# Kept statistics of a normalised context, and reordered VectorE work, in a chain of eight transformer stages

## What was changed

The context normalised in ca is stored to DRAM (`z_dram`), and ded loads it from there and neither takes statistics of the context nor normalises it; TensorE transposes it as loaded. The mean and variance of each context row from ca are kept, turned into the reciprocal root mean square once in dff, and rms uses those. The mean and reciprocal deviation of `x` from dff are kept, and dsa uses those. In rms the residual add of the batch before runs at the end of turn 1 instead of the start of turn 2, and the context is normalised in turn 2, behind two score evictions, instead of at the end of turn 1. In ca and xl the copy of turned probabilities is issued ahead of the first context job's lower half.

```diff
+        self.as_loaded = name in ("ded", "xl")
+        self.norms_context = name in ("ca", "rms")
...
             def ctx_in(s, bb, first):
                 if not first:
-                    if s.norm == "raw":
+                    if s.as_loaded:
                         j = s.index["C", 1]
-                        wait(sp, s, f"job_ready{j % s.nj}", bb - 1, j // s.nj + 1)
+                        wait(sp, s, f"job_ready{s.bank(('C', 1))}", bb - 1, j // s.nj + 1)
                     else:
                         wait(sp, s, "c_ready", bb - 1, 1)
-                sp.dma_start(cin[0:CW, :, :], io["ctx_1024"][bass.ds(bb, 1)].rearrange(
+                source = z_dram if s.name == "ded" else io["ctx_1024"]
+                sp.dma_start(cin[0:CW, :, :], source[bass.ds(bb, 1)].rearrange(
                     "b (c p) d -> p (b c) d", p=CW)).then_inc(sems["ctx_in"], 16)
+            def z_out(bb):
+                wait(sp, ca, "c_ready", bb, 1)
+                sp.dma_start(z_dram[bass.ds(bb, 1)].rearrange("b (c p) d -> p (b c) d", p=CW), cz[0:CW, :, :]).then_inc(s_zout, 16)
...
             with sp.Fori(1, B - 1) as b:
                 ctx_in(ca, b + 1, False)
+                z_out(b)
...
             def power(s, bb):
-                rows_, n = (S, GB if s.kind == "feed" else 1) if s.kind == "feed" or s.self_kv else (CW, 1 + NC)
+                if s.name == "dsa":
+                    return
+                rows_, n = (CW, 1 + NC) if s.name == "ca" else (S, GB if s.kind == "feed" else 1)
...
+                    if s.name == "dff" and isinstance(g, int) and g == 0:
+                        pool.wait_ge(s_csq, 2)
+                        nc.gpsimd.tensor_tensor(crs[0:CW, :], csq[0:CW, :], half[0:CW, 0:1].to_broadcast([CW, B * NC]),
+                                                ALU.pow).then_inc(s_crs, 1)
...
             def stats(s, bb, part):
-                if s.norm == "raw":
+                if s.norm == "raw" or s.name == "dsa":
                     return
-                n = 1 if s.self_kv else 1 + NC
-                rows_ = S if s.self_kv else CW
+                n = 1 + NC if s.name == "ca" else 1
+                rows_ = CW if s.name == "ca" else S
...
+                    if s.name == "ca":
+                        copy(cmv[0:CW, bass.ds(bb * NC, NC), :], mv[0:CW, 1:1 + NC, :]).then_inc(s_ckept, 1)
+            def kept_now(s, bb):
+                if s.name == "dsa":
+                    if isinstance(bb, int) and bb == 0:
+                        dve.wait_ge(s_xkept, 2 * G)
+                    copy(now[0:S, 0:2].unsqueeze(1), xkept[0:S, bass.ds(bb, 1), :]).then_inc(sems["now"], 1)
+                if s.name == "rms":
+                    if isinstance(bb, int) and bb == 0:
+                        dve.wait_ge(s_crs, 1)
+                    copy(now[0:CW, 0:NC], crs[0:CW, bass.ds(bb * NC, NC)]).then_inc(sems["now"], 1)
             def normed(s, bb, part):
+                if part and not s.norms_context:
+                    return
...
+                elif s.name == "ca":
+                    if not (isinstance(bb, int) and bb == 0):
+                        dve.wait_ge(s_zout, 16 * bb)
                     for c in range(NC):
                         last = norm(cz[0:CW, c, :], cin[0:CW, c, :], CW, 1 + c)
+                    last.then_inc(sems["c_ready"], 1)
+                elif s.name == "rms":
+                    wait(dve, s, "ctx_in", bb, 16)
+                    wait(dve, s, "now", bb, 1)
+                    for c in range(NC):
+                        last = nc.vector.tensor_scalar(cz[0:CW, c, :], cin[0:CW, c, :], now[0:CW, c:c + 1], None, ALU.mult)
                     last.then_inc(sems["c_ready"], 1)
...
# VectorE's turn in the stages of 16 wide heads
-                        if before and n == s.lag_v:
+                        if before and n == s.lag_v and s.name != "rms":
                             final(*before)
...
+                        if upcoming and n == 2 and s.name == "rms":
+                            normed(*upcoming, 1)
+                            key_column(*upcoming)
                         jobs(s, b, upcoming, n, 0)
...
                         if upcoming and n == 0:
+                            kept_now(*upcoming)
                             stats(*upcoming, 0)
...
+                        if before and n == s.lag_v - 1 and s.name == "rms":
+                            final(*before)
                         if not s.self_kv:
                             recip_four(s, b, n)
-                        if upcoming and n == 1:
+                        if upcoming and n == 1 and s.name != "rms":
                             normed(*upcoming, 1)
-                            key_column(*upcoming)
...
# VectorE's turn in the stages of 64 wide heads
                         for job in jobs[:1]:
-                            if job[0].on_dve(job[2]):
+                            if job[0].on_dve(job[2]) and job[2][0] != "C":
                                 evac(*job)
                         if due_t := behind(s, b, before, i, LAG_T):
                             probs_out(*due_t)
+                        for job in jobs[:1]:
+                            if job[0].on_dve(job[2]) and job[2][0] == "C":
+                                evac(*job)
...
# feed_normed
+                if s.name == "dff":
+                    copy(xkept[0:S, bass.ds(g * GB, GB), 0], mv[0:S, 0:GB, 0]).then_inc(s_xkept, 1)
+                    copy(xkept[0:S, bass.ds(g * GB, GB), 1], rst[0:S, 0:GB]).then_inc(s_xkept, 1)
# start of dff
+                    nc.vector.tensor_tensor(csq[0:CW, :], cmv[0:CW, :, 0], cmv[0:CW, :, 0], ALU.mult).then_inc(s_csq, 1)
+                    dve.wait_ge(s_csq, 1)
+                    nc.vector.scalar_tensor_tensor(out=csq[0:CW, :], in0=csq[0:CW, :], scalar=1e-6, in1=cmv[0:CW, :, 1],
+                                                   op0=ALU.add, op1=ALU.add).then_inc(s_csq, 1)
```

More of the change, by code:

```diff
@@ L199, in counts @@
                 c |= dict(maxed=H, exped=H, normed=H, turned=H, turned_out_v=H // 2, turned_out_a=H // 2)
-        if self.norm != "raw":
+        if self.norm != "raw" and self.name != "dsa":
             c |= dict(stats=1, aggr=1, var=1, rstd=1)
@@ L203, in counts @@
                 c |= dict(square=1)
+        if self.name in ("dsa", "rms"):
+            c |= dict(now=1)
         if not self.self_kv:
             c |= dict(ctx_in=16)
-            if self.norm != "raw":
+            if self.norms_context:
                 c |= dict(c_ready=1)
@@ L328, in program @@
         sq = sb("sq", [P, 8])
+        xkept = sb("x_kept", [P, B, 2])
+        now = sb("kept_now", [P, 4])
+        cmv = sb("ctx_mv_kept", [P, B * NC, 2])
+        csq = sb("ctx_square", [P, B * NC])
+        crs = sb("ctx_rms", [P, B * NC])
         var = sb("var", [P, 8])
@@ L360, in program @@
         sk_s = nc.dram_tensor("skew_s", [S, U], F32, kind="Internal").ap()
+        z_dram = nc.dram_tensor("ctx_normed", [B, J, D], F32, kind="Internal").ap()
         seg_rows = nc.dram_tensor("seg_rows", [3, F], F32, kind="Internal").ap()
@@ L397, in program @@
         s_even = once("s_even")
+        s_zout, s_xkept, s_ckept, s_csq, s_crs, s_now = (
+            once(n) for n in ("s_zout", "s_xkept", "s_ckept", "s_csq", "s_crs", "s_now"))
         s_wsa, s_wca, s_wl1, s_wxl, s_wr, s_wxf = (once(n) for n in ("s_wsa", "s_wca", "s_wl1", "s_wxl", "s_wr", "s_wxf"))
@@ L677, in ctx_in @@
                 if not first:
-                    if s.norm == "raw":
+                    if s.as_loaded:
                         j = s.index["C", 1]
-                        wait(sp, s, f"job_ready{j % s.nj}", bb - 1, j // s.nj + 1)
+                        wait(sp, s, f"job_ready{s.bank(('C', 1))}", bb - 1, j // s.nj + 1)
                     else:
                         wait(sp, s, "c_ready", bb - 1, 1)
-                sp.dma_start(cin[0:CW, :, :], io["ctx_1024"][bass.ds(bb, 1)].rearrange(
+                source = z_dram if s.name == "ded" else io["ctx_1024"]
+                sp.dma_start(cin[0:CW, :, :], source[bass.ds(bb, 1)].rearrange(
                     "b (c p) d -> p (b c) d", p=CW)).then_inc(sems["ctx_in"], 16)
+            def z_out(bb):
+                wait(sp, ca, "c_ready", bb, 1)
+                sp.dma_start(z_dram[bass.ds(bb, 1)].rearrange("b (c p) d -> p (b c) d", p=CW), cz[0:CW, :, :]).then_inc(s_zout, 16)
             ctx_in(ca, 0, True)
             ctx_in(ca, 1, False)
+            z_out(0)
             for n in range(2):
@@ L732, in _ @@
             pads(0)
-            wait(sp, ca, "c_ready", B - 1, 1)
+            z_out(B - 1)
+            sp.wait_ge(s_zout, 16 * B)
             ctx_in(ded, 0, True)
@@ L769, in _ @@
             ff_load(B - 1)
-            wait(sp, ded, "c_ready", B - 1, 1)
+            wait(sp, ded, f"job_ready{ded.bank(('C', 1))}", B - 1, ded.index["C", 1] + 1)
             ctx_in(xl, 0, True)
@@ L1241, in _ @@
         def _(dve):
```

(30 more changed lines are left out.)

## The computation

```python
# layer 0: self attention (sa), then cross attention (ca), 16 heads of 64
cn = layer_norm(ctx, ncg, ncb)              # eps 1e-5, gain and bias
# layer 1 (dsa, ded: 16 heads of 16; dff: feed forward)
x  = _layernorm(tgt, ln1_g, ln1_b)          # eps 1e-5
...
xs = _layernorm(src, ln2_g, ln2_b)          # src is the context, eps 1e-5
h  = relu(_layernorm(tgt, ln3_g, ln3_b) @ ff_w1 + ff_b1)   # the same tgt
result = result + (h @ ff_w2 + ff_b2)
# layer 2 (xl: relative positions, 16 heads of 64; xff: feed forward)
# reads the context as it is
# layer 3 (rms: 16 heads of 16)
c = context * rsqrt(mean(context * context) + 1e-6) * g_c
```

## Where the time went without the edit

| | |
|---|---|
| time, median of 3 runs | 1747.4 us (1746.45 to 1752.28) |
| profiled execution, its own time | 1757.93 us |
| its span | 1756.0 us |
| PE (TensorE matmul) busy | 1588.7 us, 90% |
| DVE (VectorE) busy | 1026.8 us, 58% |
| ACT (ScalarE) busy | 874.4 us, 50% |
| POOL (GpSimd) busy | 670.8 us, 38% |

### Profiler output for the unedited kernel

How to read it: one execution, slowest core, us unless ns; L and a number is a source line. 1 busy time by engine, 2 the same in 40 slices (tenths; PEclk the granted TensorE clock), 3 DMA queues, 4 the chain that set the end, 5 groups by cost and what they waited for, 6 DMA issues and landing times. The chain is left out here.

```text
span 1756.0 us, 44097 instructions
## 1 busy us (share of the span) xinstructions
PE 1588.7 (90%) x12588; PEld 1197.0 (68%) x12588; DVE 1026.8 (58%) x3504; ACT 874.4 (50%) x2722; POOL 670.8 (38%) x972
## 2 busy tenths in 40 slices
PE   6999999999999997779999889999999988988886
PEld 5777678877777685546666666667666766766664
DVE  2455655555555456766777455556555655567675
ACT  3455544444444423446666455555555553266663
POOL 1223222222222205545555355455554552134342
PEclk9899999999999998889999899999999999999997
DMA  8600023000000122000000254334433441000000
GB/s 241 94 0 0 0 31 124 4 6 9 9 9 9 75 78 67 1 13 22 15 24 18 68 150 119 100 110 122 128 97 105 118 120 32 10 16 15 19 12 22
DMA packets 74259, 97.19 MB, mean 55 GB/s; under 512 B 13520, under 2 KB 70454, under 8 KB 73910
## 3 DMA queue, kind: packets, MB, share of 16 engines
q1 hardware_dynamic: 74166, 96.00, 19.7%
HBM read 64.77 MB, written 31.21 MB: 55 GB/s over the span
## 5 line engine op out<-in xcount | busy, mean ns | idle before, releaser
L902 POOL TENSOR_SCALAR probs<-probs,rr 112x375 f32<-112x375 f32 (+1 forms) x384 | 201.9, 526 | 579.7 <-DVE rr L1554 576.4
L1176 ACT ACTIVATE probs<-biased,mx 112x375 f32<-112x375 f32 (+1 forms) x384 | 205.7, 536 | 413.7 <-DVE mx L1549 394.7
L1251 DVE COPY probs_T<-ps_turned 125x336 f32<-125x336 f32 (+1 forms) x384 | 163.1, 425 | 173.3 <-PE ps_turned L2014 168.3
L941 POOL TENSOR_SCALAR v<-v,rr 112x375 f32<-112x375 f32 x256 | 148.9, 600 | 213.2 <-DVE rr L1433 213.2
L1549 DVE CUSTOM_DVE_ANT_0 biased<-ps_four,w 112x375 f32<-112x375 f32 x256 | 138.7, 542 | 119.8 <-PE ps_four L2006 115.2
L1077 ACT ACTIVATE v<-w,mx 112x375 f32<-112x375 f32 x256 | 154.2, 607 | 98.6 <-DVE mx L1422 98.4
L867 POOL TENSOR_TENSOR bd_stage<-bd_stage,content_mask 112x486 f32<-112x486 f32 x128 | 168.4, 1336 | 81.3 <-DVE bd_stage L1355 81.2
L2014 PE MATMUL ps_turned<-ident,probs 112*125 112x112 f32 (+1 forms) x896 | 172.6, 286 | 14.7 <-ACT att_T L1011 11.1
L2014 PEld LDWEIGHTS ps_turned<-ident,probs 112*125 112x125 f32 (+1 forms) x896 | 124.7, 182 | 80.3 <-issue 43.5
L2006 PE MATMUL ps_four<-kT,qz 64*112 64x375 f32 (+1 forms) x768 | 143.9, 452 | 2.5 <-DVE mx L1549 2.5
L2033 PE MATMUL ps_turned<-probs_T,v 125*64 125x112 f32 (+1 forms) x1792 | 129.2, 271 | 14.3 <-DVE probs_T L1251 13.9
(11 more groups left out here) (242 smaller groups left out, 3786.5 us busy)
## 6 DMA issues: line engine op xcount, KB each, us to landing
skew_xl<-bd_stage SPq DMA_DIRECT2D x128, 212.6 KB, 2.6
w<-skew_xl SPq DMA_DIRECT2D x128, 164.1 KB, 2.6
ctx_in<-in_ctx SPq DMA_DIRECT2D x32, 375.0 KB
w<-skew_ca SPq DMA_DIRECT2D x7, 375.0 KB, 19.4
region_a<-in_L_xattn_ca_wkv SPq DMA_DIRECT2D x1, 2048.0 KB, 14.3
region_b<-in_L_xattn_ff_w SPq DMA_DIRECT2D x2, 1024.0 KB, 6.4
region_b<-in_L_xattn_W SPq DMA_DIRECT2D x2, 1024.0 KB, 6.4
region_b<-in_L_xattn_sa_wkv SPq DMA_DIRECT2D x2, 640.0 KB, 7.0
```

The lines of the kernel that those rows point to most:

```text
L902: nc.gpsimd.tensor_scalar(pb[0:S, k, 0:s.NK], pb[0:S, k, 0:s.NK], rr[0:S, k:k + 1], 1.0, ALU.mult, ALU.mult).then_inc(sems["normed"], 1)
L941: nc.gpsimd.tensor_scalar(pb8[0:S, k, :], pb8[0:S, k, :], rr8[0:S, k:k + 1], 1.0, ALU.mult, ALU.mult).then_inc(sems["normed"], 1)
L1176: nc.scalar.activation(pb[0:S, k, 0:s.NK], tb[0:S, i % 2, 0:s.NK], ACT.Exp, bias=mx[0:S, k:k + 1], scale=-1.0, accum_out=rs[0:S, k:k + 1]) ...
L1251: return nc.vector.tensor_copy(out, in_)
```

## Timing with the edit

Run time went down by 1.5%.

The kernel after takes 1723.49 us (median of 4 runs, 1721.88 to 1727.36), the kernel before 1749.84 us beside it: a ratio of 0.9847 with a 95% interval of 0.9805 to 0.9888, 26 us less (20 to 34 us by the interval). The profiled execution took 1721.88 us, its span is 1719.8 us at a mean granted clock of 0.975 (before: 0.961).

A forecast was written before the change was run, and what follows sets the result against it. TensorE was taken to set the end, so only its idle gaps could be won. Rms wait 8, sooner rms evictions 3, ded 3, dsa 2, ca and xl 1, less dff 1: 16 us, so 1731 us, range 1719 to 1742.

The forecast's parts named there:

- The causal stage dsa: In dsa, the statistics and GpSimd's power leave the batches: 2 us gained of 21 idle.
- the 21 us of idle time: TensorE's idle time in dsa's stretch, busy 99.16 of 120 us; the prediction expected to win 2 us of it.
- GpSimd's power: In dsa, work on GpSimd that goes along with the statistics; the two together were put at 2 us.
- ded was put at 3 us: In ded, normalising (1.14 us a batch) and statistics leave VectorE; TensorE's 18 us idle is many small waits: 3 us gained.
- The wait of rms for the residual add: In rms, a batch's first value product waits for the previous batch's add; 1.2 of 1.66 us kept in seven batches: 8 us.
- the add goes into VectorE's idle time: In rms, the add moves ahead of the reciprocals, into VectorE's 1.26 us idle before the exponentials are done; part of the 8 us.
- Freed VectorE time in rms: In rms, context statistics taken off VectorE make the score evictions sooner: 3 us more gained.
- ca and xl were put at 1 us net: Bank of turned probabilities freed somewhat sooner, less a context store and a small copy: 1 us net gain.
- Its way to a slower kernel: Later context halves in ca and xl cost TensorE about 1 us in 16 batches, rms's gain mostly lost: 1754 us; slower: 0.04.
- The additions in dff: Small additions in dff were put at a cost of 1 us.

## Review

### Why the prediction was right in direction, and too small

The forecast was a gain of 16 us, to 1731 us; measured were 1723.5 us, a gain of 26 us. The main cause of the outcome is the statistics no longer taken in the stages dsa and ded: with the kept statistics of these two alone the kernel's ratio was 0.9903 (17 us of 1756; 11 to 23 by the interval), and with dsa's alone 0.9945 (9.7 us; 4.6 to 14.6). The copy of turned probabilities ahead of the context's lower half alone gave 0.9962 (6.6 us of 1751; 0.4 to 13), and the new order of VectorE's work in rms alone 0.9964 (6.3 us; 0.5 to 12). The product of the three, 0.9830, lies inside the interval of the whole change (0.9805 to 0.9888).

- **The causal stage dsa was put at 2 us.** This is the term that was mis-sized most: with its statistics kept, and nothing else changed, the kernel gained 9.7 us. At the full clock a batch gained only 0.40 us (13.21 to 12.81 us), about 3 us in all, which is less than the low end of the interval. The rest, by the traces, is TensorE's clock. dsa keeps TensorE busy for 9.5 of 13.2 us, and in the three profiled kernels with the old dsa the stretch from its first residual add to its last took 115.1 to 118.0 us, with batches of 16.3 us at a granted clock of 0.72; in the five with kept statistics it took 103.7 to 108.7 us. From before to after, the granted clock of the stretch rose from 0.85 to 0.95. That is one profile of each kernel, and the turn from dsa to ded, 29.2 us before and 22.1 after, took 27.1 us in one kernel with the kept statistics too, so these two traces cannot tell how much of their 11.4 us is the change and how much is chance. The clock has two levels, 1.2 and 2.4 GHz, and a mean between them is time spent at the lower one. The prediction read the 21 us of idle time and not the 0.93 clock in the same row, which besides held the end of dff, before dsa's scores begin at about 663 us, and only part of dsa. What made the clock fall less often is not shown by itself. What changed in the traces is TensorE's wait for GpSimd's scaled probabilities in dsa, from 8.7 us, the longest 1.4, to 6.6 us, the longest 0.9. GpSimd's power, which the prediction named, did not hold that scaling: in a batch of before, GpSimd idled 0.85 us between the power and its next work, until VectorE's row maxima were there. These maxima stood behind VectorE's statistics. The scaling itself took 1.06 us beside the normalising of `x`, where after it took 0.93. The Trainium skill, page "TensorE: Matmul & The Clock Gate", Part 1, says that the throttled state is the default and activity releases it; the traces agree in that the lower clock is met most in dsa, the attention stage in which TensorE is least busy (72% of a batch at the full clock).
- **ded was put at 3 us.** At the full clock its batch went from 24.97 to 24.78 us, 1.3 us in all, though VectorE lost 16.6 us of work there: TensorE had waited for little of it. The prediction took the 1.14 us of rms for the normalising in ded too; that one, which also subtracts the mean, took 1.66 us in most batches. Its context statistics also left the last batch of dsa: that batch took 15.69 us with dsa's own statistics kept alone, and 13.89 us after.
- **The wait of rms for the residual add was put at 1.2 of 1.66 us a batch, 8 us.** The wait went, as forecast. With the order alone a batch gained 0.84 us, 5.9 us over seven, since the normalised context became a new wait (3.6 us over six batches) and the normalising itself grew from 1.14 to 1.55 us. The step "the add goes into VectorE's idle time" gave the wrong reason: with the add put back behind the reciprocals and the normalising left late, a batch took 23.60 us as against 23.59.
- **Freed VectorE time in rms was put at 3 us.** That step failed. With the new order the kept statistics gave 0.06 us a batch, 0.4 us in all. In the old order they cost time: with all kept statistics and the old order the ratio was 0.9980, and with rms taken out of them 0.9903. A batch took 25.08 us at the full clock against 24.49 before, and in most batches 25.84 us at a granted clock of 0.93. The normalising then began 0.28 us behind the start of the reciprocals instead of 0.10, met GpSimd's scaling, and the three instructions took 1.55 us instead of 1.14; the wait for the add behind them grew from 1.66 to 2.26 us, which is the 0.59 us of the full clock; the other 0.76 us came with the lower clock. In the whole change the normalising no longer stands ahead of the add, so this price is not seen.
- **ca and xl were put at 1 us net.** The copy ahead alone took a batch of ca from 45.69 to 44.87 us, 5.7 us over seven, and left xl at 57.7 us. In ca the value product had waited up to 1.67 us a batch for a copy of turned probabilities that stood behind a subtraction, which itself waited for ScalarE; afterwards TensorE waits up to 0.9 us for the subtraction (5.0 us over the stage). The prediction had opened no row of ca, where TensorE's waits for that copy, 11.8 us over eight batches, were as large as the one of rms that it built on. Its way to a slower kernel, a later lower half, did occur, at 5 us, and was outweighed. The store of the normalised context (375 KB a batch) left next to no mark: a batch of ca took 44.90 us with it and 44.87 without.
- **The additions in dff were put at a cost of 1 us.** No run has them alone, so this term stays open.

That 1723.5 us lies in the range of 1719 to 1742 us is in part luck, since errors of both signs met. Three terms were too large, by about 6 us together (both of rms, and ded), and two too small, by about 13 us (dsa, and ca with xl), by the medians.

### What to carry to other kernels

List the waits of the bounding engine for every stage that a change touches, the small edits too: the edit of one line in ca was worth as much as the reordering that the change seemed to be about. Where a stage leaves TensorE idle for a quarter of its time, price a shorter dependency chain at the granted clock of that stage and not by its idle time alone; with a batch 0.4 us shorter at the full clock, 3 us in all, the kernel gained 9.7 us (4.6 to 14.6). The reverse was seen in rms: a wait 0.6 us longer made a batch 1.35 us longer, and 0.76 of that was the clock. Before two such batches are compared, their granted clocks must be. When an instruction stands ahead of another one that releases the bounding engine, first ask whether it can stand behind, and test parts together: the kept statistics of rms cost time in the old order and nothing in the new one.

### What the runs showed of the hardware

- VectorE's three normalising instructions (float32, SBUF to SBUF, 125x256) take 0.87 us together in the first batch of rms, where no scaling of GpSimd runs. Started 0.28 us ahead of the scaling they take 1.14 us (354, 348 and 607 ns), 0.10 us ahead of it 1.55 us (353, 689 and 675 ns), and 1.04 us behind its start again 1.55 us. GpSimd's four scalings take 2.44 to 2.47 us beside them in rms and mostly 2.29 to 2.30 us elsewhere. In dsa a normalising of `x` that started 0.15 us ahead of the scaling took 0.41 us and the scaling 1.06 us; with the two starts 0.01 us apart it took 1.10 us and the scaling 0.93. Before, and after:

```profile
710.76 0.41 DVE L1306 TENSOR_SCALAR x_z<-x,mv,rst 112x256 f32 x1
710.91 1.06 POOL L934 TENSOR_TENSOR v<-v,rr 112x448 f32<-112x448 f32 x1
```

```profile
740.71 1.10 DVE L1354 TENSOR_SCALAR x_z<-x,kept_now 112x256 f32 x1
740.72 0.93 POOL L961 TENSOR_TENSOR v<-v,rr 112x448 f32<-112x448 f32 x1
```

The Trainium skill, page "SBUF — State Buffer", section "SBUF: two separate sides", calls the port pair that VectorE and GpSimd share an exclusive lock, which the first to start keeps for its whole instruction, where VectorE's instruction is of a kind that uses the pair. The traces agree as far as they can tell: taken one by one, the normalising instructions that started ahead of the scaling ran in about 350 ns, and of those that started beside it most took about twice that. Two starts 0.01 us apart do not tell which came first.

- Identical instruction streams in dsa took 115.1 to 118.0 us in three profiles. The kernel before, timed 29 times on one chip, spread over 23 us (1739 to 1762), and the granted clock went with the time: 0.976 in the shortest execution and 0.958 in the longest. The clock of TensorE is a source of spread that a change can add to or take from.
